# Loop order of the split of turned features into high and low parts, in a recommendation tower

### Which function is being tuned?

```python
e = jnp.stack([tbl_0[ids[:, 0]], ..., tbl_26[ids[:, 26]]], axis=1)   # 2048 x 27 x 128
interactions = jnp.einsum('bfd,bgd->bfg', e, e)
z = jnp.concatenate([e.reshape(B, -1), interactions[:, triu_i, triu_j]], axis=1)
h = jnp.concatenate([z, dense_ctx], axis=1)                          # 2048 x 3823 with the last 16 dense
h = jnp.maximum(h @ W_top1 + b_top1, 0.0)                            # 512
h = jnp.maximum(h @ W_top2 + b_top2, 0.0)                            # 256
y = h @ W_top3
```

### Which lines change?

The two instructions that write a group's high and low part walk their operands sample by sample, four features each, instead of feature by feature, 128 samples each. The layouts of `x_split` and of the bank stay. In the bank, `xt[:, 0:n, :]`, one feature is 512 bytes from the next; in `x_split` the four features of a sample lie next to each other.

```diff
-                nc.scalar.copy(xs[par][:, 0, :, a:a + n].rearrange("p s f -> p f s"), xt[:, 0:n, :]).then_inc(x_high, 1)
+                nc.scalar.copy(xs[par][:, 0, :, a:a + n], xt[:, 0:n, :].rearrange("p f s -> p s f")).then_inc(x_high, 1)
...
-                nc.vector.tensor_tensor(xs[par][:, 1, :, a:a + n].rearrange("p s f -> p f s"), xt[:, 0:n, :],
-                                        xs[par][:, 0, :, a:a + n].rearrange("p s f -> p f s").bitcast(F32),
+                nc.vector.tensor_tensor(xs[par][:, 1, :, a:a + n], xt[:, 0:n, :].rearrange("p f s -> p s f"),
+                                        xs[par][:, 0, :, a:a + n].bitcast(F32),
                                         ALU.subtract).then_inc(x_low, 1)
```

### What does the profiler show before the change?

How to read it: one execution, slowest core, us unless ns; L and a number is a source line. 1 busy time by engine, 2 the same in 40 slices (tenths; PEclk the granted TensorE clock), 3 DMA queues, 4 the chain that set the end, 5 groups by cost and what they waited for, 6 DMA issues and landing times.

```text
span 596.1 us, 9652 instructions
## 1 busy us (share of the span) xinstructions
PE 535.3 (90%) x2689; PEld 490.8 (82%) x2689; DVE 427.1 (72%) x799; ACT 366.9 (62%) x745; POOL 414.8 (70%) x436
## 2 busy tenths in 40 slices
PE   1878989998999999899999989899999989988776
PEld 0767989898998989798898979799898979977664
DVE  6885858587685868777685867868585876849491
ACT  6995657375656747465665747565674756566561
POOL 6777777777777777777777777777777777776000
PEclk9998999999999999999999999999999999989896
DMA  7882122211212122221212121121211222121000
GB/s 218 263 242 62 53 52 54 56 53 50 55 53 54 52 51 53 52 52 51 54 53 51 52 54 53 49 54 53 54 53 50 53 53 53 50 54 50 1 2 1
DMA packets 24530, 37.60 MB, mean 63 GB/s; under 512 B 12864, under 2 KB 13776, under 8 KB 24512
## 3 DMA queue, kind: packets, MB, share of 16 engines
q0 software_dynamic: 13824, 28.34, 18.0%
q1 hardware_dynamic: 10688, 9.05, 5.2%
HBM read 37.35 MB, written 0.01 MB: 63 GB/s over the span
## 4 chain that ended last, share of the span: by engine, by line
PE 60%; DVE 15%; ACT 12%; issue 8%; DMA 3%; SPq 0%; DVEq 0%
PE acc L256 13%; PE acc L257 10%; PE acc L258 10%; PE gram L269 9%; ACT x_split L414 8%; PE x_turned_bank L241 8%; DVE x_split L516 7%; DMA arena<-in_w_dram 3%; DVE arena L549 3%; DVE arena L546 3%; PE acc L288 2%; PE acc L289 2%; PE acc L292 2%; DVE arena L538 1%; PE misc L299 1%
## 5 line engine op out<-in xcount | busy, mean ns | idle before, releaser
L222 POOL DMA_INDIRECT rows<-in_tbl_dram,idx x432 | 414.6, 960 | 133.6 <-issue 116.7
L435 ACT ACTIVATE arena<-gram 32x108 f32<-32x108 f32 x512 | 188.1, 367 | 34.0 <-PE gram L269 22.9
L256 PE MATMUL acc<-w_high,x_split 128*128 128x512 f32 x432 | 201.3, 466 | 3.0 <-DVE x_split L516 3.0
L538 DVE TENSOR_TENSOR arena<-gram,arena 32x108 f32<-32x108 f32 x512 | 188.2, 368 | 7.6 <-ACT arena L435 1.2
L516 DVE TENSOR_TENSOR x_split<-x_turned_bank,x_split 128x512 fp32r<-128x512 f32 (+1 forms) x112 | 128.9, 1151 | 88.4 <-ACT x_split L414 88.2
L257 PE MATMUL acc<-w_low,x_split 128*128 128x512 f32 x432 | 173.9, 403 | 0.0
L258 PE MATMUL acc<-w_high,x_split 128*128 128x512 f32 x432 | 173.0, 400 | 0.0
L414 ACT CAST x_split<-x_turned_bank 128x512 fp32r<-128x512 f32 (+1 forms) x112 | 117.5, 1049 | 55.1 <-PE x_turned_bank L241 54.9
L256 PEld LDWEIGHTS acc<-w_high,x_split 128*128 128x128 f32 x432 | 130.7, 303 | 9.2 <-DVE x_split L516 6.2
L257 PEld LDWEIGHTS acc<-w_low,x_split 128*128 128x128 f32 x432 | 134.8, 312 | 0.3
L258 PEld LDWEIGHTS acc<-w_high,x_split 128*128 128x128 f32 x432 | 131.9, 305 | 0.6
(11 more groups left out here) (42 smaller groups left out, 281.0 us busy)
## 6 DMA issues: line engine op xcount, KB each, us to landing
arena<-in_w_dram SPq DMA_DIRECT2D x27, 256.0 KB, 3.6
rows<-in_tbl_dram,idx POOLq DMA_INDIRECT x432, 2.5
packed<-in_dense_ctx_dram SPq DMA_DIRECT2D x64, 2.0 KB
arena<-in_w_tail_dram SPq DMA_DIRECT2D x2, 256.0 KB, 4.0
arena<-in_W_top_dram SPq DMA_DIRECT2D x2, 256.0 KB, 4.0
idx<-in_ids_dram SPq DMA_DIRECT2D x16, 13.5 KB, 1.7
arena<-in_w_tail_dram SPq DMA_DIRECT2D x1, 224.0 KB
b<-in_b_top_dram SPq DMA_DIRECT2D x1, 128.0 KB, 3.3
```

The lines of the kernel that those rows point to most:

```text
L222: nc.gpsimd.indirect_dma_start(rows[:, slot, :], None, t[f"tbl_{f}"], bass.IndirectOffsetOnAxis(ap=idx[par][:, f:f + 1], axis=0),).then_in ...
L256: nc.tensor.matmul(acc[par][:, :], xh, w1h[:, f, :], start=f == 0, stop=False)
L435: nc.scalar.mul(d, gram[q % 2][a:a + FP, :, 0, a:a + NF], 0.5).then_inc(gram_half, 1)
L538: ins = nc.vector.tensor_tensor(d, gram[q % 2][a:a + FP, :, 1, a:a + NF], d, ALU.add)
```

### How fast was the old version?

| | |
|---|---|
| median of 3 runs | 595.58 us (592.71 to 596.4) |
| the profiled execution's own time | 597.93 us |
| its span in the profile | 596.1 us |
| busy: PE, DVE, ACT, POOL | 535.3, 427.1, 366.9, 414.8 us |
| chain that ended last | PE 60%, DVE 15%, ACT 12%, issue 8% |
| gather, median from issue to landing | 2.5 us |

### Faster or slower?

Change in run time: -1.1%.

The changed kernel takes 588.74 us (median of 4 runs, 586.11 to 589.5) against 595.35 us before (median of 4 runs, 592.71 to 596.4). The ratio is 0.9888, with a 95% interval from 0.9842 to 0.9933: faster by 1.1%. Timed again later beside other kernels it took 587.67 us against 596.52 us, ratio 0.985 (0.983 to 0.9871). The profiled execution of after took 586.11 us, the shortest of its four, with a span of 584.3 us; that of before took 597.93 us. So the two profiles lie 11.8 us apart, where the medians lie 6.6 us apart.

A forecast was written before the change was run, and what follows sets the result against it. The prediction took the gathers on GpSimd as the bound, so only the 9 to 10 us by which TensorE trails them could be won: 595.6 less 8 to 9, forecast as 587 us, range 583 to 597.

The forecast's parts named there:

- Price of the jumps: In the high and low part, x_split accesses going 128 bytes further per element cost about 0.46 us per instruction; about 0.45 saved.
- The PSUM read with a step of 512 bytes: In both changed instructions, expected to cost nothing; if 0.45 us each, about 625 us; chance of over 1% slower 0.10.
- The path: TensorE's 34 waits for the low part, 27.8 us, lose about 0.9 us each, some 25 to 30 us.
- the rule that the gathers cap it: 432 gathers fill GpSimd almost without a real wait, so only TensorE's 9 to 10 us behind them can be won.
- The trail: Last gather's rows land near 551 us, its group is turned at 560.9: TensorE trails the gathers by 9 to 10 us.
- The stretch behind that turn: The 35 us after the last group's turn stay, but for about 0.6 us of the last split.
- the gathers don't shorten: On GpSimd, 432 gathers of 0.96 us with 0.30 us of issue between them keep their length.

### Why was the prediction right, and where it was thin?

The main cause: the changed instructions lost the price of a jump with every element, 1049 to 571 ns and 1151 to 672 ns, TensorE stopped waiting for them (27.8 to 3.1 us in all), and from then on it waited for gathered rows (9.5 to 39.5 us), so that only the time by which it trailed the gathers came off the span: the turn of the last group came 9.15 us earlier in one profile and 7.7 us in another. That is the predicted mechanism, and 587 us was forecast where 588.74 us was measured (587.67 us in a second timing). Some of its terms were off and did no harm, and one held by luck.

- Price of the jumps: forecast at 0.45 us for each instruction, measured 0.48 us for each, and 0.50 us for those of 512 elements; the forecast had set a mean that holds smaller instructions against instructions of 512 elements. The forms of 512 elements now take 586 and 691 ns, within 1 ns of what the same operations take without any step.
- The PSUM read with a step of 512 bytes: forecast as free, and it is; had it cost anything, those times would not agree.
- The path: forecast was that the split itself was worth 25 to 30 us, and the gathers would let 9 to 10 us through. With 84 of the 432 gathers left out the changed kernel took 555.32 us, while the kernel before, without the same gathers, stayed at 596.27 us. So without the gathers' limit the split is worth 41 us, more than the waits in front of the turn added up to; the rule that the gathers cap it was right, and it hid the low estimate. The page before had the larger figure: of the chain that ended last, 8% was the high part (L414) and 7% the low part (L516), some 88 us of 596.1, and 0.48 us less on each of these 1.05 and 1.15 us makes about 39 us, an estimate.
- The trail: the turn of the last group came 9.15 us earlier (560.88 to 551.73 us; 553.16 us in the second profile of the changed kernel), and the last gather stayed where it was (547.70 and 548.46 us). The forecast of 9 to 10 us counted the 2.5 us to the landing of the rows from the gather's end; from its issue, as the table has them, the rows land near 550.2 us, and the trail is 10.7 us, of which 0.8 and 2.2 us are left in the two profiles of the changed kernel. Of the 9.15 us, 2.6 had come by the first chunk's sum of dot products (L549 starts at 71.42 instead of 74.06 us), 1.6 in the thirteen chunks of the loop, where the pace only went from 34.2 to 34.1 us, and the rest in the last two chunks.
- The stretch behind that turn: forecast to shrink by 0.6 us, 2.6 us shorter in the profiles, most of it at a granted clock of 0.93 instead of 0.85 for the same 114 matmuls. It is no sure part of the change: the kernel that walks pairs of features, whose instructions got nearly as fast, took 35.6 us for that stretch at 0.80. What sets the clock there was not tested. The medians lie 6.6 us apart (8.9 in the second timing), the profiles 11.8.
- The thin place: "the gathers don't shorten" took their length as fixed. It isn't. In most chunks one gather is held by VectorE's sum of the dot products, with two operands in SBUF, until the first of its two instructions ends, and it loses the more, the sooner it begins after that instruction's start. The gathers lose about as much in all as before (6.8 and 6.6 us), by luck as far as the forecast goes, and so it held. With the high part changed alone such long gathers cost 13.1 us, with the low part alone 14.3 us, the gathers ended 7 us later, and the kernels took 597.62 and 597.27 us, no gain at all from instructions that were 0.48 us faster each. With one operand of the sum moved to PSUM the gathers took 945 ns on average instead of 977 with the high part alone, and the same two half changes gave 586.1 and 585.46 us.

Open: why the halves start their gather 0.5 us and the whole change 1.07 us behind the sum. In the loop both follow from when a group's rows land and what TensorE, ScalarE and VectorE do from there to the sum; no run took this apart. In the kernel before, the gathers with their holds run at just the 34.2 us for a chunk that the other engines need by themselves. A reading that fits is that a gather that runs ahead meets the sum earlier and is held longer until the two paces agree, but no run tested it.

### What carries over to other kernels?

Ask of an instruction what it would take without a step, and look for an order in which elements that are handled one after the other lie side by side in SBUF: here the jump was free on the PSUM side and cost about 1 ns for each element on the SBUF side (1088 to 586 and 1193 to 691 ns for 512 elements). Before adding up what a faster instruction saves, find the stream that will become the limit and price the gain by the distance to it; what is saved beyond that distance is worth nothing until the stream is shortened too. And a limit that another engine can hold up is not a fixed number: look at its longest instances and at what runs beside them, since a faster kernel may meet them worse.

### What did the runs show of the hardware?

- With a step of 128 bytes in SBUF at each element, 512 elements took 1.09 us on ScalarE and 1.19 us on VectorE where the same without a step took 0.59 and 0.69 us; in runs of two neighbours they took 619 and 695 ns. A step of 16 bytes was no better than one of 128: ScalarE's copy of the packed dot products (L447), 384 elements with 16 bytes from one to the next in the write, took 837 ns in the changed kernel; the high part of a group of three features, also 384 elements, took 818 ns with the step of 128 bytes and 479 ns in runs of three.
- A PSUM read with a step of 512 bytes cost nothing: 586 and 691 ns, where the same without a step took 586 and 692. One with a step of 1024 bytes, in the two instructions that move the dot products, cost less than the step in SBUF that it replaced (361 to 251 and 364 to 265 ns); no run has these two without a step.
- A gather issued by GpSimd that began beside a VectorE instruction with two SBUF operands was held and ended 0.82 to 0.84 us after it (29 of 29 beside the first instruction of the sum, in the kernels before and after); with one of the operands in PSUM the 0.94 us of a gather stayed (14 of 14, with the high part changed alone).
